# Row maxima of two narrow attentions: 64 instead of 72 rows, two heads at once on two row tiles

**Profiler page.** The page is one execution under the profiler, slowest core; times in us unless marked ns, Lnnn a source line. Parts: engine busy times, 40 slices in busy tenths (PEclk is TensorE's granted clock), DMA queues, the critical chain, the costliest instruction groups (busy, mean ns, idle before and its releaser), DMA issues. The chain is left out here.

```text
span 3945.4 us, 61576 instructions
## 1 busy us (share of the span) xinstructions
PE 3289.7 (83%) x22625; PEld 1590.3 (40%) x22625; DVE 2419.8 (61%) x4382; ACT 1802.9 (46%) x3345; POOL 392.5 (10%) x551
## 2 busy tenths in 40 slices
PE   5997808969999437574599999999899899999997
PEld 2443204532332326453244444444455444444443
DVE  5775983258886643252466666667433476777776
ACT  2664600025777103232366656656222366666664
POOL 1111600020000243403100000000000000000000
PEclk7998955878999769787699999999899799999998
DMA  3001000011000339405100000000000000000000
GB/s 98 26 26 45 1 0 0 1 54 46 25 14 1 122 102 255 122 38 157 45 12 12 12 12 7 12 12 7 17 16 11 28 12 12 12 12 12 12 12 14
DMA packets 119053, 141.21 MB, mean 36 GB/s; under 512 B 17576, under 2 KB 102584, under 8 KB 116920
## 3 DMA queue, kind: packets, MB, share of 16 engines
q1 hardware_dynamic: 98832, 112.11, 9.4%
q10 hardware_dynamic: 13824, 12.64, 1.1%
q0 software_dynamic: 6144, 12.86, 1.1%
HBM read 82.63 MB, written 37.75 MB: 31 GB/s over the span
## 5 line engine op out<-in xcount | busy, mean ns | idle before, releaser
L903 DVE TENSOR_REDUCE a_neg_max<-a_s_ps 128x1 f32<-128x1024 f32 x512 | 626.8, 1224 | 199.8 <-PE a_s_ps L765 199.5
L765 PE MATMUL a_s_ps<-a_keys,a_q_own 64*128 64x512 f32 x1024 | 561.4, 629 | 41.3 <-issue 30.8
L871 ACT ACTIVATE a_probs<-a_s_ps,a_neg_max 128x1024 f32<-128x1024 f32 x512 | 572.9, 1119 | 13.0 <-DVE a_neg_max L903 12.9
L835 PE MATMUL a_o_ps<-a_probsT,a_values 128*64 128x512 f32 x2048 | 569.4, 620 | 0.0
L913 DVE COPY a_probsT<-a_t_ps 128x512 f32<-128x512 f32 x512 | 353.8, 691 | 339.9 <-PE a_t_ps L848 339.5
L765 PE MATMUL a_s_ps<-a_keys,a_q_swap 64*128 64x512 f32 x1024 | 561.5, 629 | 0.0
L882 ACT COPY a_probsT<-a_t_ps 128x512 f32<-128x512 f32 x512 | 299.5, 585 | 499.4 <-PE a_t_ps L848 492.6
L848 PEld LDWEIGHTS a_t_ps<-all_ident,a_probs 64*128 64x128 f32 x8192 | 296.2, 139 | 421.8 <-issue 416.6
L848 PE MATMUL a_t_ps<-all_ident,a_probs 64*128 64x64 f32 x8192 | 365.9, 229 | 0.4 <-DVE a_probsT L913 0.3
L518 DVE TENSOR_REDUCE a2m_part_max<-a2m_m_ps 128x1 f32<-128x512 f32 x512 | 318.3, 682 | 50.9 <-PE a2m_m_ps L366 47.0
L487 ACT ACTIVATE a2m_probs<-a2m_s_ps 128x512 f32<-128x512 f32 x512 | 265.6, 603 | 132.2 <-PE a2m_s_ps L391 132.0
(11 more groups left out here) (428 smaller groups left out, 4602.2 us busy)
## 6 DMA issues: line engine op xcount, KB each, us to landing
a_q_swap<-a_q_own SPq DMA_DIRECT2D x64, 256.0 KB
f3q_slots<-f3qt_zeros SPq DMA_DIRECT2D x12, 816.0 KB, 11.8
f3ql_block_rows<-f3q_slots SPq DMA_DIRECT2D x36, 272.0 KB
f3ql_w<-in_f_qkv_w ACTq DMA_DIRECT2D x72, 128.5 KB
f3ql_w<-in_f_qkv_w SPq DMA_DIRECT2D x72, 128.5 KB
f3q_results<-f3ql_result SPq DMA_DIRECT2D x36, 256.0 KB, 3.7
a0m_ks<-a_k_parts SPq DMA_DIRECT2D x8, 576.0 KB
a0m_qs<-a_q_parts SPq DMA_DIRECT2D x48, 96.0 KB
```

Source lines behind the costliest of these rows:

```text
L765: mm = nc.tensor.matmul(s_ps[:, n % 2, half * W:(half + 1) * W], q[half], keys[b][half * DH:(half + 1) * DH, 0 if shared_keys else e, :], ...
L835: mm = nc.tensor.matmul(o_ps[half * DH:(half + 1) * DH, :], values[vb][:, kt, 0:DH] if shared_keys else values[vb][:, kt, e * DH:(e + 1) * ...
L871: nc.scalar.activation(probs[:, n % 4, :], s_ps[:, n % 2, :], ACT.Exp, bias=neg_max[:, n % 4:n % 4 + 1], accum_out=den[:, at % 4, n % 4:n ...
L903: nc.vector.tensor_reduce(neg_max[:, n % 4:n % 4 + 1], s_ps[:, n % 2, :], AX_X, ALU.max, negate=True).then_inc(max_ready, 1)
```

**Old kernel.**

| what | before |
|---|---|
| time, median of 3 (lowest to highest) | 3938.77 us (3935.26 to 3943.11) |
| the profiled execution: time, span | 3947.22 us, 3945.4 us |
| a0's main loop, 120 to 300 us: busy time of TensorE, VectorE, ScalarE | 178.29, 142.41, 123.91 of 180 us |
| a2's main loop, 950 to 1100 us: the same | 150.00, 133.95, 109.71 of 150 us |
| TensorE's granted clock in both stretches | 1.00 |
| the same, 878 to 890 us (a2's first chunks of maxima, alone) | 0.50 |

**Computes.**

```python
    def _L0_attn_ref(x, Wq, bq, Wkv, bkv, Wo, bo):      # a0; b, n, h, dh = 2, 1024, 16, 8
        q = x @ Wq + bq
        k, v = jnp.split(x @ Wkv + bkv, 2, axis=-1)
        q, k, v = (split_heads(q), split_heads(k), split_heads(v))
        dots = jnp.einsum('bhid,bhjd->bhij', q, k) * scale
        dots = jnp.where(causal_mask, mask_value, dots)
        attn = jax.nn.softmax(dots, axis=-1)
        out = jnp.einsum('bhij,bhjd->bhid', attn, v)
        return out.transpose(0, 2, 1, 3).reshape(b, n, d) @ Wo + bo

    def _L1_attn_ref(z, ...):                            # a2
        q, k, v = ...                                    # from the normed z, 16 heads of 8
        attn = jax.nn.softmax(jnp.einsum('bhqd,bhkd->bhqk', q, k) * scale, axis=-1)
        msa = jnp.einsum('bhqk,bhkd->bhqd', attn, v)
        return z + msa_cat @ W_proj + b_proj             # msa_cat: msa with its heads side by side
```

**Change tried.** The stacks' rows are put in another order, in which the last 8 of the 72 are the product of the two lowest parts. The matmuls of the maxima take rows 0 to 63 alone. A second, smaller stack holds the same 64 rows of the odd heads on partitions 64 to 127; it is copied from the first by DMA between SBUF and SBUF (by ScalarE's queue for unit 0, by SyncE's for the others). The chunks are reordered so that two heads with the same queries and keys stand next to each other, and `maxima` issues both, one on each half of the array's rows. It waits for two free banks of the three ahead of the two. In a step the order becomes: scores 0 and 1, a pair of chunks, scores 2 and 3, a pair of chunks, the sums of the step before.

```diff
-    R = 4
+    R, RO = 4, 3
     BANKS = 3
-    k_dram = nc.dram_tensor(f"{name}_k_parts", [B, G * DH, 3, HG, S], BF16, kind="Internal").ap()
+    k_dram = nc.dram_tensor(f"{name}_k_parts", [B, G, 3, DH, HG, S], BF16, kind="Internal").ap()
...
-    chunks = [(h, j, qq, c) for h, (u, Q) in enumerate(halves) for qq in range(4) for j in range(HG)
-              for c in range(2) if not causal or c * W < (4 * Q + qq + 1) * P]
+    chunks = [(h, j, qq, c) for h, (u, Q) in enumerate(halves) for qq in range(4) for pair in (0, 2)
+              for c in range(2) if not causal or c * W < (4 * Q + qq + 1) * P for j in (pair, pair + 1)]
-    ramp = 16 if causal else 7
+    ramp = 16 if causal else 8
...
+            odd_qs = [m.sb(f"odd_qs{r}", [P, NQ, 2, W], BF16) for r in range(RO)]
+            odd_ks = [m.sb(f"odd_ks{r}", [P, 2, S], BF16) for r in range(RO)]
...
+            def copy_odd(engine, u):
+                r, o = u % R, u % RO
+                if u >= RO:
+                    engine.wait_ge(max_full, chunks_to[NQ * (u - RO) + NQ - 1])
+                for Q in range(NQ):
+                    engine.wait_ge(stacks_in[Q][r], (48 if Q else 64) * (u // R + 1))
+                    if Q == 0:
+                        engine.dma_start(odd_ks[o][P // 2:P, :, :],
+                                         ks[r][0:P // 2, 1::2, :]).then_inc(odd_in[Q][o], 16)
+                    engine.dma_start(odd_qs[o][P // 2:P, Q, :, :],
+                                     qs[r][0:P // 2, Q, 1::2, :]).then_inc(odd_in[Q][o], 16)
...
-                    def maximum(i):
+                    def maxima(i):
                         h, j, qq, c = chunks[i]
                         u, Q = halves[h]
-                        if i >= BANKS:
-                            pe.wait_ge(max_taken, i - BANKS + 1)
...
-                        mm = nc.tensor.matmul(m_ps[:, i % BANKS, 0:end], qs[u % R][0:ROWS, Q, j, qq * P:(qq + 1) * P],
-                                              ks[u % R][0:ROWS, j, c * W:c * W + end], start=True, stop=not diagonal)
+                        stacks = ((qs[u % R][0:P // 2, Q, j, q_at], ks[u % R][0:P // 2, j, c * W:c * W + end]),
+                                  (odd_qs[u % RO][P // 2:P, Q, j // 2, q_at],
+                                   odd_ks[u % RO][P // 2:P, j // 2, c * W:c * W + end]))
+                        if i + 1 >= BANKS:
+                            pe.wait_ge(max_taken, i + 2 - BANKS)
+                        for n, (queries, keys) in enumerate(stacks):
+                            mm = nc.tensor.matmul(m_ps[:, (i + n) % BANKS, 0:end], queries, keys,
+                                                  start=True, stop=not diagonal)
+                            if not diagonal:
+                                mm.then_inc(max_full, 1)
                         if diagonal:
-                            mm = nc.tensor.matmul(m_ps[:, i % BANKS, end - P:end], mask[:, 0, :], mask[:, 1, :],
-                                                  start=False, stop=True)
-                        mm.then_inc(max_full, 1)
+                            for n in range(2):
+                                nc.tensor.matmul(m_ps[:, (i + n) % BANKS, end - P:end], mask[:, 0, :], mask[:, 1, :],
+                                                 start=False, stop=True).then_inc(max_full, 1)
...
                     pe.wait_ge(stacks_in[0][0], 64)
-                    for i in range(chunks_until(-1)):
-                        maximum(i)
+                    pe.wait_ge(odd_in[0][0], 32)
+                    for i in range(0, chunks_until(-1), 2):
+                        maxima(i)
...
-                        now = range(chunks_until(t - 1), chunks_until(t))
+                        now = range(chunks_until(t - 1), chunks_until(t), 2)
...
                             for i in now[j * len(now) // HG:(j + 1) * len(now) // HG]:
-                                maximum(i)
+                                maxima(i)
```

More of the change, by code:

```diff
@@ L222, in narrow_attention @@
             stacks_in = [[m.sem(f"stacks_in{Q}_{r}") for r in range(R)] for Q in range(NQ)]
+            odd_in = [[m.sem(f"odd_in{Q}_{r}") for r in range(RO)] for Q in range(NQ)]
             max_full = m.sem("max_full")
@@ L253, in store @@
                         for c in range(3):
-                            sp.dma_start(k_dram[b, :, c, :, :], parts[:, 2 * b + 1, c, :]).then_inc(stored, 16)
+                            sp.dma_start(k_dram[b, :, c].rearrange("g d j n -> g (d j) n"),
+                                         parts[:, 2 * b + 1, c, :]).then_inc(stored, 16)
                         sp.wait_ge(stored, 80 * (b + 1))
                     def load_unit(u):
-                        r, b, rows = u % R, u % B, slice(u // B * DH, (u // B + 1) * DH)
+                        r, b, g = u % R, u % B, u // B
                         if u >= R:
                             sp.wait_ge(scores_full, (u - R + 1) * NS * HG)
-                        src = k_dram[b, rows].rearrange("d c j n -> (d c) (j n)")
+                        src = k_dram[b, g].rearrange("c d j n -> (c d) (j n)")
                         sp.dma_start(ks[r][0:ROWS, :, :].rearrange("p h n -> p (h n)"),
@@ L265, in load_unit @@
                             for a in range(3):
-                                src = q_dram[b, Q, a, rows].rearrange("d j n -> d (j n)")
+                                src = q_dram[b, Q, a, g * DH:(g + 1) * DH].rearrange("d j n -> d (j n)")
                                 sp.dma_start(qs[r][3 * DH * a:3 * DH * (a + 1), Q, :, :].rearrange("p h n -> p (h n)"),
-                                             src[:, None, :].to_broadcast([DH, 3, HG * W])
+                                             src[None, :, :].to_broadcast([3, DH, HG * W])
                                              ).then_inc(stacks_in[Q][r], 16)
@@ L282, in _ @@
                     load_shift(0)
+                    copy_odd(sp, 1)
                     load_unit(2)
                     load_unit(3)
+                    copy_odd(sp, 2)
                     for t in range(NSTEPS):
@@ L291, in _ @@
                             load_unit(u + R - 1)
+                        if (Q, k) == in_unit[NS // 2] and u + R - 1 < U:
+                            copy_odd(sp, u + R - 1)
                 @block.gpsimd
@@ L356, in project_v @@
                         mm.then_inc(v_made, 1)
-                    def maximum(i):
+                    def maxima(i):
                         h, j, qq, c = chunks[i]
                         u, Q = halves[h]
-                        if i >= BANKS:
-                            pe.wait_ge(max_taken, i - BANKS + 1)
-                        qt = 4 * Q + qq
-                        end = width(Q, qq, c)
-                        diagonal = causal and c * W <= qt * P < (c + 1) * W
-                        mm = nc.tensor.matmul(m_ps[:, i % BANKS, 0:end], qs[u % R][0:ROWS, Q, j, qq * P:(qq + 1) * P],
-                                              ks[u % R][0:ROWS, j, c * W:c * W + end], start=True, stop=not diagonal)
+                        q_at, end = slice(qq * P, (qq + 1) * P), width(Q, qq, c)
+                        diagonal = causal and c * W <= (4 * Q + qq) * P < (c + 1) * W
+                        stacks = ((qs[u % R][0:P // 2, Q, j, q_at], ks[u % R][0:P // 2, j, c * W:c * W + end]),
[8 more added lines that the diff above has]
+                                mm.then_inc(max_full, 1)
                         if diagonal:
-                            mm = nc.tensor.matmul(m_ps[:, i % BANKS, end - P:end], mask[:, 0, :], mask[:, 1, :],
-                                                  start=False, stop=True)
-                        mm.then_inc(max_full, 1)
+                            for n in range(2):
+                                nc.tensor.matmul(m_ps[:, (i + n) % BANKS, end - P:end], mask[:, 0, :], mask[:, 1, :],
+                                                 start=False, stop=True).then_inc(max_full, 1)
                     def turn_max(h):
@@ L439, in _ @@
                                 pe.wait_ge(stacks_in[Q][u % R], (48 if Q else 64) * (u // R + 1))
+                                pe.wait_ge(odd_in[Q][u % RO], (16 if Q else 32) * (u // RO + 1))
                         for j in range(HG):
@@ L478, in _ @@
                         cast_mid(2 * b + 1)
+                    copy_odd(act, 0)
                     for t, (u, Q, k) in enumerate(steps):
```

**Forecast.** The prediction took TensorE to bound the second attention's loop, with the wait for banks taking back the saved matmul time. Loops +17 and +12, first chunks +5 and copies +4 us summed to +38 us: 3975 us, between 3938 and 4005.

**Outcome.** Run time went up by 2.5%.

The changed kernel takes 4034.65 us (median of 4 runs, 4024.41 to 4049.72) against 3937.98 us for the kernel before in the same comparison: a ratio of 1.0247, 95% interval 1.021 to 1.0284, or 97 us more. The profiled executions have spans of 4022.6 us after and 3945.4 us before.

The account below looks back on a forecast made before the run.

Parts of the forecast that it names:

- the forecast mechanism: Second attention's loop: the second pair waits for two free banks, closing a loop of 3.03 us, 0.13 over the step before.
- the way from the second pair to the next first pair: Second attention's step: last chunk to sums 0.30 us, sums 1.00, two scores 0.46, then the first pair: 1.76 us.
- the way back: Second attention's step: first pair to VectorE's start 0.42 us, to TensorE's next weights load 0.75, load 0.1: 1.27 us.
- the causal attention, "+12 us": Causal attention's loop: the same loop of waits with narrower chunks, over 96 steps, put at +12 us.
- The second attention's loop, "+17 us": Second attention's loop: a step of 3.03 us, 0.13 over before, over 128 steps about +17 us.
- the starts, "some +2 us each time, +4": Ahead of the first maxima: the extra copy to the second stack costs some +2 us each time, +4 us.
- The first chunks, "+5 us": First chunks, running alone, in both attentions: a similar wait, about 0.3 us a pair at halved clock, 24 pairs: +5 us.
- The saving, "up to 0.46 us a step": Second attention's loop: a pair takes about as long as one chunk, 0.23 us, saving TensorE up to 0.46 us a step.
- The way to the other side: Both loops: VectorE keeps a reduction in hand, step 2.75 us, some 3918 us; chance of faster by over 0.2%: 0.17.

**Why the prediction was right in direction and too small.**

Forecast was a slower kernel, 3975 us, by 37 us; measured were 4034.65 us, 97 us more than before and outside the range up to 4005.

**The main cause: the pairs close a loop between TensorE and VectorE.** The second pair of a step (a pair is two matmuls of maxima, each into a bank of its own) wants two of three banks free, so it waits until VectorE has reduced the first chunk of the first pair; the sums and two scores stand behind it on TensorE, and ahead of the next first pair; and that pair is what VectorE then waits for. This was the forecast mechanism, and it held: a step of the second attention was predicted at 3.03 us and measured at 3.03 us (2.84 before). That the two agree to the hundredth is luck: the way from the second pair to the next first pair took 1.85 us instead of 1.76, and the way back 1.18 instead of 1.27, where 0.1 us had been allowed between a weights load and its matmul, which start 0.01 us apart. With the maxima one at a time again and all else of the change kept, both loops fell back to within 4.2 us of before (281.8 and 380.1 us, from 309.9 and 406.6) and the kernel to 3990.31 us: the pairs cost some 44 of the 97 us by the medians, 55 us by the loops of the traces. With the reductions cut in half the step of the changed kernel in the second attention fell by 0.27 us, and that of the kernel before by nothing. A fourth bank, or a pair whose two matmuls wait singly, was not tried.

**Failed step: the causal attention, "+12 us".** Its loop grew by 32.3 us, 0.34 us a step and not 0.125; 28 us of that went when the pairs were undone. I had carried a rounded share of the second attention's loss over and read no step of the causal one. Its traces, read from one start of the sums to the next, show what that missed. Twelve steps, after which the pattern repeats, took 32.0 us before, 2.67 a step, as chunks and sums are narrower there; after they took 36.4 us, 3.03 a step, and each of the twelve grew, by 0.17 to 0.50 us. The narrow chunks had shortened TensorE's own work, but not by as much the circle of waits, which also holds mask matmuls: in a step at the diagonal it took 0.43 us from the second pair to the sums, 1.65 to the next first pair, 0.43 to VectorE's start and 0.74 until the next second pair's load, 3.25 us together. With the reductions cut in half the twelve steps took 33.3 us, and in the kernel before 31.3. How the 2 us still between these two divide wasn't tried.

**The second attention's loop, "+17 us"**, grew by 29.4 us. The forecast set its 3.03 us against 2.90, the mean step before, which holds work that is in some steps only; the step made of the same terms was 2.84 us, so the loss was 0.19 us a step and not 0.13. Read from the sums' starts, eight steps took 24.8 us after and 23.3 before. That makes some 20 us in the loop, whose last steps hold no maxima and are as long as before (2.40 us). The other 9 us lie in its first eight steps, which ran at a lower granted clock: 0.51 from 966 to 990 us and still 0.67 from 1000 to 1010 us, against 0.74 from 904 to 920 us before and 1.00 from there (1.00 is the level of 2.4 GHz, 0.50 that of 1.2). That is not shown to come from the pairs: the kernel before with halved reductions, its matmuls untouched, had 0.66 from 895 to 950 us and needed 387.5 us for this loop, 10 us more than unchanged, all of it in the first eight steps.

**Failed step: the starts, "some +2 us each time, +4".** They cost 16.0 and 16.7 us. I had priced one more copy and overlooked the other part of the change, the new layout of the key parts, whose store runs on a quarter of the DMA engines (share 0.25 and 97 GB/s, against 0.89 and 326). With the old layout, its store and its loads put back and the pairs and copies kept, the first chunks came 10 us earlier in each attention, the first score of the causal one another 14 us, and the kernel took 4006.59 us, 28 us less. In the causal attention 8 of these 10 us are the earlier issue of the load that waits for the store. So the layout, by its store above all, is the second cause. The copy itself still costs 6 to 7 us a start then, three times my estimate.

**The first chunks, "+5 us"**: in the second attention the mechanism held and the size was a little high. A pair starts every 1.39 us against 1.20 for two reductions; I had taken 0.3 us a pair, of which 24 make 7 us and not 5, and the second attention's 16 pairs lost 2.9 us in all. In the causal one the stretch grew by 9.0 us, but it ends in both kernels when the load of the maxima's shift lands (TensorE idled 13.4 us for it before and 19.1 after), so it doesn't show what the pairs cost there. With the old store the stretch was 16.7 us, shorter than the 21.4 before.

**The saving, "up to 0.46 us a step"**, was too high even for a kernel without the wait. The two matmuls of a pair run together, but between a score and a pair, and again between a pair and a score, TensorE's starts are 0.31 to 0.33 us apart instead of the 0.22 us from chunk to score before. Added up without waits (0.53 from score to pair, 0.33 to the next score, 0.53 to the second pair, 0.32 to the sums, 1.00 through them) a step of TensorE is 2.71 us, 0.13 under before and not 0.46. The Trainium skill, in "TensorEngine Tiling (Array Packing)", section "Key Properties", says that a change of tiling mode drains TensorE; the distances between scores and pairs, 0.1 us wider each way, agree. From a pair to the sums it is 0.32 us, and from a chunk to the sums before it was 0.30.

The way to the other side, that VectorE keeps a reduction in hand and the step falls to 2.75 us, did not come about: VectorE idles 0.55 us a step.

**What to carry to other kernels.**

Matmul time taken from the engine that is busy all the time is no gain if the same change makes it wait for more at once: follow the wait around, from the buffer's release to the next work and back, and add up that circle before adding up busy times. A matmul on half the rows between others on all rows pays to get in and out. And when a layout in DRAM is changed for the reader's sake, look at how many runs the writer's side falls into, and at the share of DMA engines during that transfer.

**What the runs showed of the hardware.**

- A store from 128 partitions to four runs of 64 KB used 0.25 of the DMA engines at 97 GB/s; the same parts as 2 KB rows to a spread target used 0.89 at 326 GB/s (with the end of the queries' store beside them).
- Two matmuls of 64 rows on the two halves of the array started 0.01 us apart and lasted 0.39 us both; passing from a matmul on 75 rows to such a pair, or back, took about 0.1 us more than from one to the next on 75 and 72 rows.
- TensorE's granted clock came to 1.00 within 16 us of the start of the second attention's loop in the kernel before, and within 44 us in the changed one; since it also came late in the kernel before with shorter reductions (0.66 over the 55 us from 895 us), what decides it stays open.
- In the same 60 us of work of the layers between the attentions, the granted clock was 0.84 to 0.85 in all four kernels with second stacks and 0.69 to 0.70 in both without. These layers took 506 to 507 us with them and 520 us without; why isn't shown.
